# Another order of the attention groups in one TensorE program, with the second normalisation batch later

## The edit

The order of the groups in a step, and the tile that each works on, become: OT (t - 4), WO (t - 5, before t - 4), PT (t - 2, before t - 3), T (t), S (t - 1), V (t - 1), PV (t - 2, before t - 3), proj (t). The loop has 37 steps and not 36. The output of OT lies in bank 5 beside the last scores, and not in bank 6. VectorE and ScalarE follow the new order. The normalisation of tiles 2 to 7 (y_here and layer_stats) moves from ahead of the loop into step 1, and T of tile t is fed by a normalisation in its own step. The warm-up matmuls are placed anew.

```diff
--- before.py
+++ after.py
...
 TX, TY = 2 + 2 * REACH, SH + 2 * REACH
 LO = 5
 assert WH * WX * SH == P and WY <= WH * SH
-LAST = 4
-WARM_FIRST, WARM_AT, WARM_UP = (10, 6, 4, 8), 4, 6
+LAST = 5
+WARM_FIRST, WARM_AT, WARM_UP = (10, 0, 0, 14), 1, 8
 VW = DH + 1
 EPS = 1e-5
...
         qk_ps, v_ps = psum[:, 0:2, 0:2 * P], psum[:, 0:2, 3 * P:4 * P]
         s_ps, y_ps = psum[:, 2:6, 0:P], bank[4][:, 256:256 + C]
-        o_ps, oT_ps, xT_ps, pT_ps = psum[:, 6:8, 0:HP * VW], bank[6][:, 0:256], bank[6][:, 256:256 + P], bank[7]
+        o_ps, oT_ps, xT_ps, pT_ps = psum[:, 6:8, 0:HP * VW], bank[5][:, 256:512], bank[6][:, 256:256 + P], bank[7]
         table = nc.dram_tensor("table", [TW * TW, PATCH], F32).ap()
         t4 = table.rearrange("(y x) (s c) -> y x s c", y=TW, s=4)
...
                     act.wait_ge(S["proj_ok"], j + 1)
                     past(act, S["S_ok"], j - 1)
                     nc.scalar.activation(qk[:, b].rearrange("p i a t -> p i (a t)"), qk_ps, ACT.Copy).then_inc(S["qk_ok"], 1)
-                    nc.scalar.activation(tg[:, bass.ds(j, 1), 0].rearrange("p o t -> p (o t)"), bank[0][:, 2 * P:3 * P], ACT.Tanh,
-                                         bias=bgh[:, 0:1], scale=0.5).then_inc(S["tg_ok"], 1)
-                if live(t, 3):
-                    j, b = t - 3, (u - 3) % 2
+                    for a in (1, 0):
+                        nc.scalar.activation(tg[:, j, a], bank[a][:, 2 * P:3 * P], ACT.Tanh, bias=bgh[:, a:a + 1], scale=0.5).then_inc(S["tg_ok"], 1)
+                if live(t, 2):
+                    j, b = t - 2, (u - 2) % 2
                     act.wait_ge(S["PT_ok"], j + 1)
...
                 if live(t, 1):
-                    j = t - 1
-                    nc.scalar.activation(tg[:, bass.ds(j, 1), 1].rearrange("p o t -> p (o t)"), bank[1][:, 2 * P:3 * P], ACT.Tanh,
-                                         bias=bgh[:, 1:2], scale=0.5).then_inc(S["tg_ok"], 1)
+                    j, b = t - 1, (u - 1) % 2
                     act.wait_ge(S["V_ok"], j + 1)
                     past(act, S["PV_ok"], j - 3)
-                    nc.scalar.activation(vv[:, (u - 1) % 4, :, :, 0:DH], v_ps.rearrange("p l (hp d) -> p l hp d", d=DH), ACT.Copy).then_inc(S["v_ok"], 1)
-                if live(t, 2):
-                    j, b = t - 2, (u - 2) % 2
+                    nc.scalar.activation(vv[:, j % 4, :, :, 0:DH], v_ps.rearrange("p l (hp d) -> p l hp d", d=DH), ACT.Copy).then_inc(S["v_ok"], 1)
                     act.wait_ge(S["sub_ok"], j + 1)
                     nc.scalar.activation(pr[:, b], pr[:, b], ACT.Exp, scale=DH ** -0.5).then_inc(S["P_ok"], 1)
+                if t == TURN_AT:
+                    nc.scalar.activation(warm[:], eps[:], ACT.Sqrt)
                 if t == TURN_AT + 1:
-                    nc.scalar.activation(warm[:], eps[:], ACT.Sqrt)
                     turned(0)
                 if t == TURN_AT + 2:
                     turned(2)
...
             dve.wait_ge(S["lroot_ok"], 1)
             nc.vector.reciprocal(rstd[:, 0:PRE], lroot[:, 0:PRE]).then_inc(S["lstd_ok"], 1)
             dve.wait_ge(S["lstd_ok"], 1)
-            normed(0, 0)
-            y_here(PRE, PRE2, 1)
-            layer_stats(1, PRE, PRE2)
             def body(t, u):
+                if live(t, 0):
+                    normed(t, u % 2)
                 if live(t, 4):
...
                     past(dve, S["WO_ok"], j - 1)
-                    nc.vector.scalar_tensor_tensor(og[:, b].rearrange("p a t -> p (a t)"), tg[:, bass.ds(j, 1)].rearrange("p o a t -> p (o a t)"), 1.0,
+                    nc.vector.scalar_tensor_tensor(og[:, b].rearrange("p a t -> p (a t)"), tg[:, j].rearrange("p a t -> p (a t)"), 1.0,
                                                    oT_ps, ALU.add, ALU.mult).then_inc(S["og_ok"], 1)
-                if live(t, 0):
-                    dve.wait_ge(S["T_ok"], t + 1)
-                    past(dve, S["V_ok"], t - 3)
-                    nc.vector.tensor_scalar(xT[:, u % 4], xT_ps, lng[:, 0:1], lnb[:, 0:1], ALU.mult, ALU.add).then_inc(S["xT_ok"], 1)
-                if live(t, 4):
-                    j = t - 4
+                if live(t, 5):
+                    j = t - 5
                     dve.wait_ge(S["WO_ok"], j + 1)
                     dve.wait_ge(S["xbias"], j // CHUNK + 1)
                     xj = X[:, slot(j)]
...
                             if q:
                                 dve.wait_ge(S["sq31_ok"], 1)
                             nc.vector.tensor_tensor(x31g[:, q].rearrange("p (d g c) -> p d g c", d=2, c=CG), e, o, ALU.add).then_inc(S["x31g_ok"], 1)
-                if live(t, -1):
-                    normed(t + 1, (u + 1) % 2)
-                if live(t, 3):
-                    j, b = t - 3, (u - 3) % 2
-                    dve.wait_ge(S["PV_ok"], j + 1)
-                    past(dve, S["OT_ok"], j - 1)
-                    o4 = o_ps.rearrange("p h (hp v) -> p h hp v", v=VW)
-                    r4 = rden[:, b].rearrange("p (h hp) -> p h hp", h=2)
-                    nc.vector.reciprocal(r4, o4[:, :, :, DH]).then_inc(S["rden_ok"], 1)
-                    dve.wait_ge(S["rden_ok"], j + 1)
-                    nc.vector.tensor_tensor(on[:, b].rearrange("p (hp h d) -> p h hp d", h=2, d=DH), o4[:, :, :, 0:DH],
-                                            r4.unsqueeze(3).to_broadcast([P, 2, HP, DH]), ALU.mult).then_inc(S["on_ok"], 1)
+                if live(t, 0):
+                    dve.wait_ge(S["T_ok"], t + 1)
+                    past(dve, S["V_ok"], t - 3)
+                    nc.vector.tensor_scalar(xT[:, u % 4], xT_ps, lng[:, 0:1], lnb[:, 0:1], ALU.mult, ALU.add).then_inc(S["xT_ok"], 1)
+                if t == 1:
+                    y_here(PRE, PRE2, 1)
+                    layer_stats(1, PRE, PRE2)
                 if live(t, 1):
                     j, b = t - 1, (u - 1) % 2
                     sc = s_ps.rearrange("p h (a k) -> p h a k", k=64)
...
                     nc.vector.tensor_tensor(pr[:, b].rearrange("p (a h k) -> p h a k", a=2, k=64), sc,
                                             mx[:, b].rearrange("p (h a) -> p h a", h=4).unsqueeze(3).to_broadcast([P, 4, 2, 64]),
                                             ALU.subtract).then_inc(S["sub_ok"], 1)
+                if live(t, 2):
+                    j, b = t - 2, (u - 2) % 2
+                    dve.wait_ge(S["PV_ok"], j + 1)
+                    past(dve, S["OT_ok"], j - 1)
+                    o4 = o_ps.rearrange("p h (hp v) -> p h hp v", v=VW)
+                    r4 = rden[:, b].rearrange("p (h hp) -> p h hp", h=2)
+                    nc.vector.reciprocal(r4, o4[:, :, :, DH]).then_inc(S["rden_ok"], 1)
+                    dve.wait_ge(S["rden_ok"], j + 1)
+                    nc.vector.tensor_tensor(on[:, b].rearrange("p (hp h d) -> p h hp d", h=2, d=DH), o4[:, :, :, 0:DH],
+                                            r4.unsqueeze(3).to_broadcast([P, 2, HP, DH]), ALU.mult).then_inc(S["on_ok"], 1)
                 if t in STATS_AT:
                     first, last = STATS_AT[t]
...
                 if t == TURN_AT + 1:
                     dve.wait_ge(S["edge_T"], 1)
                     for half, x_, h in ((0, HX + 1, 0), (1, 0, 1)):
-                        i = nc.vector.tensor_copy(img[C * half:C * half + C, x_, 1:1 + N], bank[5][C * half:C * half + C, 256 + 64 * h:256 + 64 * h + 64])
+                        i = nc.vector.tensor_copy(img[C * half:C * half + C, x_, 1:1 + N], bank[7][C * half:C * half + C, 256 + 64 * h:256 + 64 * h + 64])
                     i.then_inc(S["edge_img"], 1)
                     dve.wait_ge(S["NT_ok"], 2)
                     to, of = image(1)
...
         @block.tensor
         def _(pe):
-            def warm_up(n):
+            def warm_up(n, b=0):
                 for _ in range(n):
-                    nc.tensor.matmul(bank[0][:, 0:P], mean_of[:], ident[:], start=True, stop=True)
+                    nc.tensor.matmul(bank[b][:, 0:P], mean_of[:], ident[:], start=True, stop=True)
             pe.wait_ge(S["ident_ok"], 1)
...
             def body(t, u):
-                if live(t, 0):
-                    pe.wait_ge(S["xh_ok"], t + 1)
-                    past(pe, S["on_ok"], t - 3)
-                    past(pe, S["xT_ok"], t)
-                    nc.tensor.transpose(xT_ps, xh[:, u % 2].rearrange("p t c -> p (t c)"), ident[:]).then_inc(S["T_ok"], 1)
+                past(pe, S["sub_ok"], min(t - 1, NT))
                 if live(t, 4):
...
                     i.then_inc(S["OT_ok"], 1)
-                if live(t, 3):
-                    j, b = t - 3, (u - 3) % 2
-                    pe.wait_ge(S["P_ok"], j + 1)
-                    for hp in range(HP):
-                        i = nc.tensor.transpose(pT_ps[:, hp * P:hp * P + P], pr[:, b, hp * P:hp * P + P], ident[:])
-                    i.then_inc(S["PT_ok"], 1)
-                if live(t, 4):
-                    j, b = t - 4, (u - 4) % 2
+                if live(t, 5):
```

(72 more changed lines are left out.)

## The computation

```python
x = x + attention(gn(x))    # x is (1, 64, 64, 64) float32, gn a group norm with 32 groups
x = x + deformable_conv(gn(x))  # 3x3 taps at learnt offsets, with masks

def attention(msa):         # per column: 64 tokens, 8 heads of 32
    x = layernorm(msa) * ln_g + ln_b
    q, k, v = x @ Wq, x @ Wk, x @ Wv
    gate = sigmoid(x @ Wg + bg)
    attn = softmax(q @ k.T / sqrt(32))
    return (gate * (attn @ v)) @ Wo + bo
```

## Baseline

| what | value |
|---|---|
| time, median of 3 (lowest to highest) | 288.23 us (287.89 to 290.6) |
| the profiled execution, its span | 288.51 us, 286.8 us |
| TensorE matmul busy | 247.9 us, 86% |
| TensorE weight load busy | 206.6 us, 72% |
| VectorE busy | 192.0 us, 67% |
| ScalarE busy | 162.5 us, 57% |
| GpSimd busy | 64.9 us, 23% |
| chain that ended last | TensorE 71%, VectorE 13%, ScalarE 10% |
| granted TensorE clock, first eight of 40 slices of the span, in tenths | 9 9 7 5 7 9 9 9 |

### One profiled run, no edit

The page is one execution under the profiler, slowest core; times in us unless marked ns, Lnnn a source line. Parts: engine busy times, 40 slices in busy tenths (PEclk is TensorE's granted clock), DMA queues, the critical chain, the costliest instruction groups (busy, mean ns, idle before and its releaser), DMA issues.

```text
span 286.8 us, 13317 instructions
## 1 busy us (share of the span) xinstructions
PE 247.9 (86%) x5560; PEld 206.6 (72%) x5560; DVE 192.0 (67%) x669; ACT 162.5 (57%) x382; POOL 64.9 (23%) x210
## 2 busy tenths in 40 slices
PE   7927888777988998898988889679999999999993
PEld 6615766566776777676766667569999999999983
DVE  0375688889877787778876653875675856758420
ACT  2323545546656666667666551547666666766661
POOL 2018518138853223322333330000000000000000
PEclk9975799999999999999999979979999999999998
DMA  7620000000100011000200022322232222322351
GB/s 137 88 51 0 3 2 5 2 6 2 34 9 2 2 23 23 5 2 3 41 7 2 7 42 61 92 65 89 82 98 84 89 95 81 97 83 91 101 125 40
DMA packets 23910, 13.41 MB, mean 47 GB/s; under 512 B 19562, under 2 KB 19818, under 8 KB 23850
## 3 DMA queue, kind: packets, MB, share of 16 engines
q1 hardware_dynamic: 20682, 11.89, 15.9%
q10 hardware_dynamic: 3168, 0.66, 1.4%
HBM read 10.19 MB, written 2.34 MB: 44 GB/s over the span
## 4 chain that ended last, share of the span: by engine, by line
PE 71%; DVE 13%; ACT 10%; issue 4%; DVEq 0%; POOL 0%; ACTq 0%; POOLq 0%
PE psum L1183 14%; PE psum L1173 12%; PE psum L1097 9%; PE psum L1061 7%; PE psum L1194 6%; ACT pT L571 5%; PE psum L1036 4%; PE psum L990 3%; PE psum L1071 3%; ACT vv L578 3%; PE psum L1156 2%; PE psum L1025 2%; PE psum L1030 2%; DVE mx L774 2%; PE psum L1085 2%
## 5 line engine op out<-in xcount | busy, mean ns | idle before, releaser
L622 ACT ACTIVATE wsT<-psum 128x384 f32<-128x384 f32 x96 | 40.3, 491 | 13.1 <-PE psum L1173 12.9
L1183 PE MATMUL psum<-wsT,win 128*64 128x80 f32 x1024 | 43.6, 239 | 0.4 <-ACT smp L628 0.4
L1183 PEld LDWEIGHTS psum<-wsT,win 128*64 128x64 f32 x1024 | 38.3, 140 | 5.9 <-ACT wsT L622 5.4
L1173 PE MATMUL psum<-ident,ws 128*128 128x128 f32 x288 | 38.9, 281 | 3.4 <-DVE ws L861 3.4
L1097 PE MATMUL psum<-xT,wqkg 64*128 64x128 f32 x384 | 32.2, 301 | 8.0 <-ACT vv L578 5.0
L858 DVE TENSOR_TENSOR ws<-tg 128x144 f32<-128x144 f32 (+2 forms) x192 | 37.5, 264 | 1.3 <-issue 1.1
L628 ACT ACTIVATE smp<-psum 128x320 f32<-128x320 f32 x64 | 24.5, 435 | 21.6 <-PE psum L1183 21.6
L1173 PEld LDWEIGHTS psum<-ident,ws 128*128 128x128 f32 x288 | 31.2, 141 | 5.9 <-DVE ws L861 2.8
L1097 PEld LDWEIGHTS psum<-xT,wqkg 64*128 64x128 f32 x384 | 26.6, 200 | 11.6 <-issue 8.0
L564 ACT ACTIVATE qk<-psum 128x512 f32<-128x512 f32 x32 | 19.1, 598 | 26.4 <-PE psum L1097 26.4
L875 DVE TENSOR_TENSOR SQ<-psum,Y 128x64 f32<-128x64 f32 x32 | 7.1, 223 | 35.3 <-PE psum L1194 35.3
(11 more groups left out here) (155 smaller groups left out, 412.7 us busy)
## 6 DMA issues: line engine op xcount, KB each, us to landing
win<-padded SPq DMA_DIRECT2D x32, 128.0 KB
win<-padded SPq DMA_DIRECT2D x32, 124.0 KB
out<-SQ SPq DMA_DIRECT2D x6, 128.0 KB, 4.1
padded<-X SPq DMA_DIRECT2D x42, 16.0 KB
X<-in_x SPq DMA_DIRECT2D x2, 256.0 KB, 5.7
X<-in_x ACTq DMA_DIRECT2D x2, 256.0 KB, 5.7
padded<-X SPq DMA_DIRECT2D x16, 14.0 KB
out<-SQ SPq DMA_DIRECT2D x2, 96.0 KB, 2.3
```

The source lines that it names most:

```text
L622: nc.scalar.activation(wsT[:, b, 3 * a:3 * a + 3].rearrange("s k t -> s (k t)"), bank[a][:, 0:3 * P], ACT.Copy).then_inc(S["wsT_ok"], 1)
L1173: i = nc.tensor.transpose(bank[k // 3][:, k % 3 * P:k % 3 * P + P], ws[:, b, k], ident[:])
L1183: i = nc.tensor.matmul(bank[3 + s_ // 4][C * g:C * g + C, 0:LO * 64].rearrange("c (k r n) -> c k r n", k=LO, r=2)[:, :, :, s_ % 4 * SH:s_ ...
```

## Expected

Short waits on a ring through all three engines were taken to bound the attention, just above TensorE's work. 288.2 - 8 (steady steps) - 1 (statistics) - 1.5 (prelude) + 1 (tail) = 278.7 us, between 274.5 and 284.

## Measured

The kernel now needs 3.4% less time.

The changed kernel took 279.12 us (median, 278.84 to 280.05) against 288.91 us of the kernel before, measured beside it; the ratio is 0.966, with a 95% interval of 0.961 to 0.972. The forecast was 278.7 us.

What follows compares the result with a forecast made beforehand.

Steps and rivals of the forecast that it cites:

- The step of 3.7 us: Steady attention: the step falls from 4.05 to about 3.7 us, 0.35 us in each of 23 steps, 8 us.
- three waits: TensorE's steady step: waits of 0.31 us for the gated product, 0.16 for transposed exponentials, 0.18 for copied values are removed.
- the projection comes after PV, which covers the copy of the values: Steady step: PV ahead of the projection hides the copy of the values, removing TensorE's 0.18 us wait.
- the covers: Steady step: S and V cover the copy of the exponentials (0.16 us wait), PV the copy of the values (0.18 us).
- TensorE's own hand-overs: Steady step: what is left is TensorE's own 3.6 us and some hand-overs, about 3.7 us a step.
- Steps with statistics: The four or so attention steps that also hold statistics: bound by VectorE, about 0.2 us saved each, 1 us.
- The prelude: Ahead of the steady steps: first projection earlier, most given back to third tile's statistics, warm-ups nearer first tiles; 1.5 us saved.
- 3.03 us wait for xT: Prelude: the first projection no longer waits 3.03 us for xT behind the statistics, but most of that is given back.
- The tail: End of attention: the 37th step and the later end of WO cost about 1 us.
- The other side: Clock stays low for several steps and a new wait keeps steps near 4.05 us, about 291 us; slower by over 1%: 0.04.
- the ring: Steady attention: short waits on a ring through TensorE, VectorE and ScalarE bound the 4.05 us step, just above TensorE's work.

## Looking back

### Why the prediction came out right in sum, and where it was wrong

**The total.** 278.7 us were forecast and 279.1 measured. That the two are so close is in part luck: the steady steps saved about 3 us less than the 8 forecast, and the time up to the projection of tile 5 (3.5 us saved) and the last steps (0.2 us lost) came out better than the forecast 1.5 saved and 1 lost by about as much. The main cause of the gain is the new order of TensorE's groups with the shorter lag of softmax and WO a step later: with it, but with the warm-ups and the early normalisation of the kernel before (the old prelude), the kernel took 281.65 us against 288.02, and the steady step fell from 4.05 to 3.77 us.

**The step of 3.7 us.** The prediction took away three waits, for the gated product, for the copy of the exponentials and for the copy of the values, and gave 0.35 us a step, 8 us in all. The first two went. The failed step is "the projection comes after PV, which covers the copy of the values": in the new step the copy ends at 94.24 (93.86 + 0.38) and the projection's loads start at 94.36. With the copy cut to a quarter of its elements the step fell to 3.62 us and the kernel to 275.3 us, so this wait still costs about 0.16 us a step. Five steps between tiles 10 and 31 run 0.3 to 0.5 us long: in three TensorE pauses in the middle of P V, in one inside the projection and in one ahead of it, 0.44 us after the copy of the values had ended; the cause stays open. In all, the 21 steps from tile 10 to 31 saved 4.98 us (86.00 to 81.02), 0.24 each.

**Which part of the order counts.** No single wait makes the gain; three parts of the order were taken back one by one, and each time the gain was gone. With WO back at tile t - 4 the kernel took 295.2 us (step 4.25), as the scores then wait for the residual add of the same step and the transposes of the exponentials for the division. With the values ahead of the scores it took 289.3 (4.12), and with P V ahead of both 326.0 in one run (5.04). All three are at or above the kernel before. A group's place sets what covers its wait and also what stands behind it in TensorE's queue: V waits for tanh, so whatever follows V in the queue waits for tanh too. The prediction had seen the covers, not this. The shorter lag of the transposes and P V (t - 2 and not t - 3) and the move of OT's output to bank 5 were not tried alone.

**TensorE's own hand-overs.** The prediction set about 0.1 us of hand-overs on top of TensorE's 3.6 us, 3.7 us a step. With the copy of the values cut short 3.62 us a step is what is left, so this term was large enough. In the new step a group whose tiles have another shape than those of the group ahead starts to load only 0.07 us before that one's last matmul ends: WO behind OT (95.26 + 0.44 = 95.70, loads at 95.63) and the scores behind T (96.50 + 0.27 = 96.77, loads at 96.70). A group of the same shape starts earlier: T behind the transposes of the exponentials 0.27 us before their end (96.01 + 0.65 = 96.66, loads at 96.39), P V behind V 0.22 us (97.12 + 0.45 = 97.57, loads at 97.35). It goes with the neighbour and not with the group: V starts to load 0.21 us before the end of P V in the kernel before (91.63 + 0.67 = 92.30, loads at 92.09), but 0.07 us before the end of the scores in the new one (96.70 + 0.49 = 97.19, loads at 97.12). So a change of shape costs some 0.15 to 0.2 us here, an estimate from these rows, in which the ends of matmuls are modelled. The Trainium skill, TensorEngine Tiling (Array Packing), Key Properties, says that changing the tiling mode, not just the tile, drains TensorE; the trace agrees. The old order has five changes in a step, the new one six.

**The step added up again.** Counted as the time by which loads start later than 0.07 us ahead of the end of the matmuls before them, the three waits of the old step are 0.15 us for the gated product (90.94, loads at 91.02), 0.23 for the exponentials (91.47, loads at 91.63) and 0.22 for the values (92.96, loads at 93.11), and the one left in the new step is 0.16 (94.27, loads at 94.36). An estimate from these: 4.05 - 0.60 + 0.16 + 0.17 for the sixth change of shape = 3.78 us, which is the step measured. The three waits listed in the prediction, 0.31, 0.16 and 0.18 us, are of two kinds, the first idle time of the loads and the others of the matmuls; the forecast of 0.35 us a step did not use their sum.

**Steps with statistics.** 0.2 us in each of about four steps, 1 us, were forecast. From the projection of tile 5 to that of tile 9, four such steps, the kernel before took 19.42 us, the new order with the old prelude 18.56 and the changed kernel 18.66. So this term held, at about 0.8 us.

**The prelude.** 1.5 us were forecast. The changed kernel's median is 2.5 us under that of the new order with the old prelude; in the profiled runs the difference is 2.2 us at the projection of tile 5 and 1.3 at that of tile 31, so the size is known only to about 1 us. Up to the projection of tile 5 the whole change saved 3.5 us (44.42 to 40.88), of which the order gave 1.4. The prediction named the 3.03 us wait for xT and that most of it would be given back to the Newton steps, and a part was: 4.22 us saved at the first projection, 2.48 at the fourth. It missed that the six and four warm-ups ahead of the loop stood on the path of the group norm's sums. With these ten taken away and the eight behind the sums made 14 in the kernel before, and no other edit, the first transpose came at 15.67 and not at 17.31 us, 1.64 us earlier. Two thirds of it were lost again by the fifth tile to a longer stretch at the lower clock, and the time moved by a ratio of 0.997 (0.994 to 1.001), no clear change.

The clock goes with the wait for xT and not with the warm-ups alone. In that kernel the 14 warm-ups also reach up to 1.07 us before the first tile, but TensorE then stood idle for 3.03 us ahead of the first projection, and the granted clock was 0.52 from 18 to 28 us. In the changed kernel that wait is 0.51 us, and the clock was 0.97 in this stretch, against 0.51 before. The six warm-ups of step 4, about 1.6 us in the chain of the kernel before (38.86 to 40.44), are gone too, but the next step became 0.95 us longer (5.00 against 4.05), with a wait of 0.71 us for the tile's normalisation in it. The Trainium skill, TensorE: Matmul & The Clock Gate, Part 1: The HAM clock gate, says that the array's default state is throttled to half of its pulses and that activity releases it. The release agrees with the trace: in the changed kernel the clock was 0.50 from 28 to 30 us, while TensorE worked without a pause, and 1.00 from 32 us on. A throttled start does not show here, as the granted clock is 1.00 from 0 to 16 us in both kernels.

**The tail.** 1 us was forecast for the 37th step. From the projection of tile 31 to the first matmul of the convolution it took 16.07 us against 15.88: 0.2 us. That the last steps hold little, so that WO of one more tile fits in, is the likely reason; no run tried it.

**The other side.** The forecast of 291 us as the way it might fail needed a clock that stays low and a new wait in the ring. The clock did fall in the changed kernel, to 0.50 from 28 to 30 us, after TensorE had waited 1.51 us for the third tile at 25.44, but the window from 32 us on is back at 1.00. The ring did close when V was put ahead of the scores, which shows how near it is.

### What to carry to other kernels

In a software pipeline list for each group of the bottleneck engine what it waits for and what stands behind it in the queue: a wait holds all later groups. Put behind it only work that nobody is waiting for, give the product that closes a loop one more step of lag, and keep groups of one tile shape next to each other (read from the rows here, not timed by itself). Ahead of a pipeline, a wait of the bottleneck engine can cost a second time through the clock. Check a forecast by terms; a total that fits can hide errors that cancel.

### What the runs showed that was not expected

- TensorE pauses now and then inside a group, at a clock of 1.00 and with no wait that the trace names: the same projection of twelve matmuls takes 0.94 us in most steps and 1.24 in one, P V stops for 0.20 to 0.44 us in three, and in one the projection starts 0.44 us after all it waits for. The kernel before, which is not so tight, has steps of 4.05 us with no exception from tile 13 on. The cause was not tried.
- With the neighbours V and S swapped the kernel took 289.3 us against 279.1, as much as the whole change had brought. In its profiled run 6.6 us of this arose in the attention up to tile 31 and 4.9 us behind it, where the granted clock was lower; its three fastest runs took 286.7 to 286.9 us.
